# A two-layer ranking tower on one core: the first layer's weights stand in TensorE, and the features of two tiles of 128 samples are streamed past them

### What is the reference?

```python
B, F, D = 512, 27, 128
e = stack([tbl_f[ids[:, f]] for f in range(27)], axis=1)             # 512 x 27 x 128
dots = einsum('bfd,bgd->bfg', e, e)[:, TRIU_I, TRIU_J]               # 512 x 351
h = concatenate([e.reshape(B, -1), dots, dense_ctx], axis=1)         # 512 x 3823
h = maximum(h @ W_top1 + b_top1, 0.0)                                # W_top1: 3823 x 512
h = maximum(h @ W_top2 + b_top2, 0.0)                                # W_top2: 512 x 256
y = h @ W_top3                                                       # W_top3: 256 x 1
```

### What does the change do?

The roles of the two operands in the first layer are swapped. A 128x128 piece of the weights now stands in TensorE and 256 columns go past it, the same feature of two tiles of samples (`U` pairs of tiles, `PB` = 256). One feature of one pair of tiles is twelve matmuls of 256 columns, in place of twice three of 512. `h1` comes out with its outputs in the partitions, in two banks for each pair of tiles, so the transposes of `h1` go, and ReLU and split read PSUM. The second layer is turned too and ends as `h2` with outputs in partitions; bias and ReLU of its halves are one instruction of ScalarE and one of VectorE, and the third layer is two matmuls in fp32 with `W_top3` standing. Both are done twice, in place of four times. The pair blocks `z` of two tiles are multiplied together, so those of tile 2 wait for those of tile 3. The order of steps alternates between the two tiles of a pair, the banks for transposes go from three to two, the one-hot matrices are started later (two of a step), and the halves of the last tile's dots are one feature-pair apart.

```diff
@@ -7,15 +7,16 @@
 NDENSE = 16
 H1, H2 = 512, 256
 T = B // P
+U = T // 2
+PB = 2 * P
 GF = 3
 G = F // GF
 ROW_SLOTS = 6
-TR_BANKS = 3
+TR_BANKS = 2
 W_SLOTS = 5
-SPLIT_SLOTS = 6
-SM_SLOTS = 2
+EARLY_SLOTS = 2
+SPLIT_SLOTS = 3
 SCRATCH = 4096
-N = T * G
 
 
 
@@ -27,15 +28,27 @@
 
 
 
-SEQ = tuple(x for i in range(GX // 2) for x in ((0, 2 * i), (0, 2 * i + 1), (1, i)))
-SEQ = SEQ[:-1] + ((0, GX), SEQ[-1]) + tuple((1, g) for g in (4, 5, GX, 6, 7))
-SEQ += tuple((t, g) for t in (2, 3) for g in (0, 1, 2, 3, 4, 5, 6, GX, 7))
+ORDER = (0, 1, 2, 3, 4, 5, GX, 6, 7)
+STEPS = tuple((i, g) for g in range(6) for i in range(2)) + ((0, GX), (0, 6), (0, 7), (1, 6), (1, 7))
+GROUPS = tuple((u, g) for u in range(U) for g in ORDER)
+SEQ = tuple((2 * u + i, g) for u in range(U) for i, g in STEPS)
+N = len(SEQ)
+GROUP_OF = tuple(GROUPS.index((t // 2, g)) for t, g in SEQ)
+END = tuple(max(n for n in range(N) if GROUP_OF[n] == i) for i in range(len(GROUPS)))
 FIRST = tuple(min(n for n in range(N) if SEQ[n][0] == t) for t in range(T))
 LAST = tuple(max(n for n in range(N) if SEQ[n][0] == t) for t in range(T))
 GATHERS = tuple(n for n in range(N) if SEQ[n][1] != GX)
-HELD = 11
+SUMS = (0, 1, 1, 1) + (2, 1) * 5 + (1, 2, 1, 2, 2, 1) + (2, 1) * 4 + (2, 2, 2, 1, 2, 0)
+SUMMED = tuple(sum(SUMS[:n_ + 1]) for n_ in range(N))
+DOTS_AT = {LAST[t] + h + t % 2: (t, h) for t in range(T - 1) for h in range(2)}
 FIRST_HALF = 1
-BETWEEN = 3
+BETWEEN = 1
...
-SPLITS = (("t", 0), ("t", 1), ("t", 2), ("w", 0), ("w", 1), ("w", 2))
-AT_START = len(SPLITS)
-TURNS = ((0, AT_START),)
-for n_ in range((NA - 3) // 2):
-    more = (("w", 3 + 2 * n_), ("w", 4 + 2 * n_)) + ((("t", 3 + n_ // 2),) if n_ in (0, 2, 4) else ())
-    SPLITS += more
-    TURNS += ((TURNS[-1][1], TURNS[-1][1] + len(more)),)
+W_ORDER = tuple(g * GF + c for g in ORDER for c in range(GF)) + tuple(range(F, NA))
+HOT_FIRST = min(W_ORDER.index(k) for k in range(HOT0 - 1, NA))
+HI_AT_START, LO_AT_START = 6, 2
+TABLE_TURNS = {0: 2, 2: 3, 4: 4, 6: 5}
+SPLITS, TURNS, n_w = (("t", 0), ("t", 1)), (), 0
+for n_ in range(15):
+    more = (("t", TABLE_TURNS[n_]),) if n_ in TABLE_TURNS else ()
+    many = 3 if n_ > 7 else 2 - len(more)
+    more = tuple(("w", k) for k in W_ORDER[n_w:n_w + many]) + more
+    TURNS += ((len(SPLITS) if n_ else 0, len(SPLITS) + len(more)),)
+    SPLITS, n_w = SPLITS + more, n_w + many
...
 def built(n):
 
-    return min(VC + VC // 2 + 2 * (n + 1), CHUNKS)
-def looked(n):
-    return VC if n < 0 else min(VC + VC // 2 + 2 * n, CHUNKS)
...
-        emb_hi = sb("emb_hi", [P, SPLIT_SLOTS, GF, P], fp32r)
-        emb_lo = sb("emb_lo", [P, SPLIT_SLOTS, GF, P], fp32r)
-        emb_sm = sb("emb_sm", [P, SM_SLOTS, ETI])
+        emb_hi = sb("emb_hi", [P, SPLIT_SLOTS, GF, 2, P], fp32r)
+        emb_lo = sb("emb_lo", [P, SPLIT_SLOTS, GF, 2, P], fp32r)
+        emb_sm = sb("emb_sm", [P, 2, ETI])
         w_hi = sb("w_hi", [P, NA, H1], fp32r)
         w_lo = sb("w_lo", [P, NA, H1], fp32r)
...
+        h1_ps = [[bank(f"h1_ps{u}{i}") for i in range(2)] for u in range(U)]
+        h2_ps = dot_ps
+        y_ps = dot_ps[0]
...
+        def part(n, of):
+            t, g = SEQ[n]
+            slot = of[:, GROUP_OF[n] % SPLIT_SLOTS, :, :, :]
+            return slot.rearrange("p f t b -> p f (t b)") if g == GX else slot[:, :, t % 2, :]
...
-                if n >= SPLIT_SLOTS:
-                    act.wait_ge(feature_summed, GF * (n - SPLIT_SLOTS + 1))
-                nc.scalar.activation(emb_hi[:, n % SPLIT_SLOTS, :, :], values(n), ACT.Copy).then_inc(hi_ready, 1)
+                if GROUP_OF[n] >= SPLIT_SLOTS:
+                    act.wait_ge(feature_summed, GF * (GROUP_OF[n] - SPLIT_SLOTS + 1))
+                nc.scalar.activation(part(n, emb_hi), values(n), ACT.Copy).then_inc(hi_ready, 1)
...
             def copy_lookup(c):
                 act.wait_ge(ones_used, VC * (c + 1))
+                if c > 0:
+                    act.wait_ge(w_lo_ready, W_SLOTS + c)
                 nc.scalar.activation(looked_up[:, c, :], look_ps[c][:], ACT.Copy).then_inc(lookup_copied, 1)
 
-            def finish_h1(t):
...
+            def split_h1t_hi(u):
+                if u > 0:
+                    act.wait_ge(h2_done, 2 * u)
+                for i in range(2):
+                    act.wait_ge(h1_done, 2 * u + i + 1)
+                    nc.scalar.activation(h1t_hi[:, i, :], h1_ps[u][i][:], ACT.Relu).then_inc(h1t_hi_ready, 1)
+            def finish_h2(u):
+                act.wait_ge(h2_done, 2 * u + 1)
+                if u == 0:
+                    act.wait_ge(const_loaded, 16)
+                else:
+                    act.wait_ge(y_done, u)
+                    act.wait_ge(out_stored, 16 * u)
+                nc.scalar.activation(h2[:, 0, :], h2_ps[0][:, 0:PB], ACT.Relu, bias=b2_sb[:, 0:1]).then_inc(h2_ready[0], 1)
+            def finish_y(u):
+                act.wait_ge(y_done, u + 1)
+                nc.scalar.activation(y, y_ps[0:1, 0:PB], ACT.Copy).then_inc(y_ready, 1)
 
...
-            for w in w_turn(-1):
+            for w in range(HI_AT_START):
                 split_w_hi(w)
             for n in range(N):
                 sample_major(n)
                 split_hi(n)
                 for w in w_turn(n):
-                    split_w_hi(w)
-                if n == 0 or looked(n - 1) % VC == 0 and looked(n - 2) < looked(n - 1):
-                    copy_lookup(looked(n - 1) // VC - 1)
-                if after(n, 6) is not None:
-                    finish_h1(after(n, 6))
-                if after(n, 7) is not None:
-                    split_h1t_hi(after(n, 7))
+                    if w >= HI_AT_START:
+                        split_w_hi(w)
+                if n in (1, 5, 9):
+                    copy_lookup(n // 4)
+                if n == LAST[1] + 6:
+                    split_h1t_hi(0)
+                if n == LAST[1] + 7:
+                    finish_h2(0)
+                if n == LAST[1] + 8:
+                    finish_y(0)
...
+            def split_z(t):
+                if t >= 2:
+                    dve.wait_ge(h1_done, 2)
...
+                    dve.wait_ge(z_loaded[t % 2][h], 32 * (t // 2 + 1))
+                    if h == 1:
+                        dve.wait_ge(dense_loaded[t % 2], 16 * (t // 2 + 1))
+                    v = slice(2 * h, 2 * h + 2)
+                    nc.vector.tensor_copy(z_hi[:, v, t % 2, :], z[:, v, t % 2, :]).then_inc(z_hi_ready, 1)
+                    dve.wait_ge(z_hi_ready, 2 * t + h + 1)
+                    nc.vector.tensor_tensor(z_lo[:, v, t % 2, :], z[:, v, t % 2, :],
+                                            z_hi[:, v, t % 2, :].bitcast(fp32), ALU.subtract).then_inc(z_ready, 1)
+            def split_h1t_lo(u):
+                if u > 0:
+                    dve.wait_ge(h2_done, 2 * u)
+                for i in range(2):
+                    dve.wait_ge(h1t_hi_ready, 2 * u + i + 1)
+                    nc.vector.scalar_tensor_tensor(out=h1t_lo[:, i, :], in0=h1_ps[u][i][:], scalar=0.0,
+                                                   in1=h1t_hi[:, i, :].bitcast(fp32), op0=ALU.max,
+                                                   op1=ALU.subtract).then_inc(h1t_ready, 1)
+            def finish_h2(u):
+                dve.wait_ge(h2_done, 2 * u + 2)
+                if u == 0:
...
+                    dve.wait_ge(y_done, u)
+                nc.vector.tensor_scalar(out=h2[:, 1, :], in0=h2_ps[1][:, 0:PB], scalar1=b2_sb[:, 1:2], scalar2=0.0,
+                                        op0=ALU.add, op1=ALU.max).then_inc(h2_ready[1], 1)
...
-            for half in range(3):
+            for half in range(LO_AT_START):
                 for q in range(half * VC // 2, (half + 1) * VC // 2):
                     build_ones(q)
                 split_w_lo(half)
             for n in range(N):
                 split(n)
-                for w in w_turn(n) if n else range(3, w_turn(0)[-1] + 1):
...
+                if n != 1:
+                    build_some_ones(n)
+                for w in w_turn(n):
+                    if w >= LO_AT_START:
+                        split_w_lo(w)
+                if n == 1:
+                    build_some_ones(n)
+                if n == ALL_SPLIT:
+                    dve.wait_ge(w_lo_ready, len(SPLITS))
+                    nc.vector.memset(z, 0.0).then_inc(z_zeroed, 1)
+                    dve.wait_ge(z_zeroed, 1)
+                    nc.vector.memset(z[0:1, NZ - 1, :, :], 1.0).then_inc(z_zeroed, 1)
+                if n in DOTS_AT and DOTS_AT[n][1] == 1:
+                    copy_dots(DOTS_AT[n][0])
+                if n - 3 in DOTS_AT and DOTS_AT[n - 3] in ((0, 1), (1, 1)):
+                    split_z(DOTS_AT[n - 3][0])
+                if n == LAST[1] + 6:
+                    split_h1t_lo(0)
+                if n == LAST[1] + 7:
+                    finish_h2(0)
             copy_dots(T - 1)
-            split_z(T - 1, 0)
-            split_z(T - 1, 1)
-            split_h1t_lo(T - 1)
-            finish(T - 1)
```

(200 more changed lines are left out.)

174 lines of the change are left out of this document (51 added, 123 removed).

### What does the profiler show before the change?

One profiled execution on the slowest core, in us unless ns is written; L12 is line 12 of the kernel. 1 busy time (PEld: TensorE's weight loads), 2 busy tenths in 40 slices (PEclk: granted clock), 3 DMA queues, 4 the chain that ended last, 5 costly groups with the idle time before them and its releaser, 6 DMA issues.

```text
span 155.8 us, 3824 instructions
## 1 busy us (share of the span) xinstructions
PE 139.2 (89%) x1609; PEld 108.6 (70%) x1609; DVE 78.0 (50%) x148; ACT 61.8 (40%) x132; POOL 95.4 (61%) x103
## 2 busy tenths in 40 slices
PE   2699569998999999899999999999999995999672
PEld 1476347766888876688877888898778884878351
DVE  4999499889567856445114434133133324320312
ACT  3453356664597844542320332344104407200030
POOL 3777777777778877777777777777777740000000
PEclk9999968999999999999999999999999999999999
DMA  4855787768578885362112652121125610004300
GB/s 106 289 117 174 246 273 194 250 197 260 176 218 266 265 266 173 98 163 71 53 55 55 181 99 53 56 60 53 55 55 149 132 53 0 4 4 126 52 4 1
DMA packets 19911, 19.86 MB, mean 127 GB/s; under 512 B 10735, under 2 KB 13619, under 8 KB 19894
## 3 DMA queue, kind: packets, MB, share of 16 engines
q1 hardware_dynamic: 15566, 13.01, 28.1%
q0 software_dynamic: 3072, 6.30, 14.8%
q10 hardware_dynamic: 1256, 0.31, 0.9%
HBM read 17.83 MB, written 1.77 MB: 126 GB/s over the span
## 4 chain that ended last, share of the span: by engine, by line
PE 77%; DVE 9%; DMA 7%; ACT 4%; issue 2%; ACTq 0%; DVEq 0%
PE h_ps L491 48%; PE dot_ps L522 8%; PE dot_ps L481 7%; PE tr_ps L469 6%; PE h_ps L555 4%; DVE w_lo L373 3%; DMA w_raw<-tbl_dram 3%; DMA z<-scratch_dram 2%; DVE w_hi L383 2%; DMA scratch_dram<-dots 2%; DVE emb_lo L368 1%; ACT emb_sm L293 1%; DMA looked_up<-ids_t_dram 1%; PE h_ps L487 1%; ACT emb_hi L298 1%
## 5 line engine op out<-in xcount | busy, mean ns | idle before, releaser
L277 POOL DMA_INDIRECT rows<-tbl_dram,idx x96 | 94.6, 985 | 30.7 <-issue 28.4
L491 PE MATMUL h_ps<-w_hi,emb_hi 128*128 128x512 f32 x108 | 44.9, 416 | 0.3 <-DVE w_lo L373 0.3
L491 PE MATMUL h_ps<-w_hi,emb_lo 128*128 128x512 f32 x108 | 42.6, 395 | 0.0
L491 PE MATMUL h_ps<-w_lo,emb_hi 128*128 128x512 f32 x108 | 42.3, 392 | 0.0
L368 DVE TENSOR_TENSOR emb_lo<-tr_ps,emb_hi 128x384 fp32r<-128x384 f32 x32 | 17.8, 556 | 44.9 <-ACT emb_hi L298 44.8
L293 ACT ACTIVATE emb_sm<-tr_ps 128x384 f32<-128x384 f32 x32 | 17.9, 559 | 48.6 <-PE tr_ps L469 48.6
L373 DVE TENSOR_TENSOR w_lo<-w_raw,w_hi 128x512 fp32r<-128x512 f32 x39 | 25.4, 690 | 2.2 <-ACT w_hi L306 2.2
L306 ACT ACTIVATE w_hi<-w_raw 128x512 fp32r<-128x512 f32 x39 | 22.8, 632 | 8.1 <-DMA w_raw<-tbl_dram 5.3
L491 PEld LDWEIGHTS h_ps<-w_hi,emb_lo 128*128 128x128 f32 x108 | 20.3, 188 | 5.0 <-issue 0.4
L491 PEld LDWEIGHTS h_ps<-w_hi,emb_hi 128*128 128x128 f32 x108 | 20.3, 188 | 4.1 <-DVE emb_lo L368 0.7
L491 PEld LDWEIGHTS h_ps<-w_lo,emb_hi 128*128 128x128 f32 x108 | 20.4, 189 | 3.4
(11 more groups left out here) (53 smaller groups left out, 105.4 us busy)
## 6 DMA issues: line engine op xcount, KB each, us to landing
w_raw<-w_emb_dram SPq DMA_DIRECT2D x27, 256.0 KB, 3.0
w_raw<-tbl_dram SPq DMA_DIRECT2D x6, 256.0 KB, 3.5
rows<-tbl_dram,idx POOLq DMA_INDIRECT x96, 2.7
w_raw<-w_rest_dram SPq DMA_DIRECT2D x4, 256.0 KB, 3.0
scratch_dram<-dots SPq DMA_DIRECT2D x4, 176.0 KB, 2.6
w_raw<-w_dram SPq DMA_DIRECT2D x2, 256.0 KB, 3.8
scratch_dram<-dots SPq DMA_DIRECT2D x3, 112.0 KB, 2.8
scratch_dram<-dots SPq DMA_DIRECT2D x4, 80.0 KB, 2.5
```

The lines of the kernel that those rows point to most:

```text
L277: nc.gpsimd.indirect_dma_start(out=rows[:, i % ROW_SLOTS, c, :], out_offset=None, in_=tables[f][:, :], in_offset=bass.IndirectOffsetOnAxis ...
L491: return nc.tensor.matmul(h1_ps[t % 2][:], lo if m == 2 else hi, (w_lo if m == 1 else w_hi)[:, w, :], start=start and m == 0, stop=stop an ...
```

### What were the times without the change?

| what | value |
|---|---|
| median of 3 runs | 158.91 us (158.59 to 159.61) |
| the profiled execution, time and span | 157.72 us, 155.8 us |
| granted TensorE clock, mean | 0.989 |
| TensorE matmul busy (PE) | 139.2 us, 89%, 1609 instructions |
| TensorE weight load busy (PEld) | 108.6 us, 70% |
| VectorE (DVE) | 78.0 us, 50% |
| ScalarE (ACT) | 61.8 us, 40% |
| GpSimd (POOL) | 95.4 us, 61% |
| chain that ended last | PE 77%, DVE 9%, DMA 7%, ACT 4% |
| TensorE busy, 0 to 40 us | 35.5 us |
| TensorE busy, 40 to 120 us | 78.7 us |
| TensorE busy, 120 to 156 us | 28.9 us |

### What was predicted before the run?

TensorE, busy 139.2 of 155.8 us, was taken to bound the kernel; +1.5 (work) -1.7 -1.5 (idle time) was given as about -1.7 us, so 157.0 us, range 153.5 to 160.8.

### Did it help?

Change in run time: +1.6%.

| | before | changed |
|---|---|---|
| median | 158.91 us | 161.33 us (4 runs, 160.89 to 162.31) |
| ratio to before, 95% interval | | 1.0165 [1.0113, 1.0218] |
| profiled execution, time and span | 157.72, 155.8 us | 162.31, 160.5 us |
| TensorE busy | 139.2 us | 139.3 us |

The kernel became slower by about 1.65%; the prediction had 157.0 us and 160.8 us as its upper end. One number of the table before has to be mended: TensorE's busy time from 0 to 40 us was 31.6 us, not 35.5.

A forecast was written before the change was run, and what follows sets the result against it.

The forecast's parts named there:

- its idle time falls: TensorE over the kernel: waits that the change removes go, counted as -1.7 and -1.5 us in the sum.
- the wait for the low part of `h1t`: Second layer: TensorE's wait of 1.7 us goes, since two steps lie between.
- the waits at the end: End of kernel: waits for ReLU, turned copy, bias and y, some 2 us, shrink to about 0.8.
- The strongest way to the other side: First steps: VectorE's one-hot matrices and splits pace them, TensorE loses 3 to 4 us, 160.5 us; slower by over 1%: 0.27.
- TensorE's work, plus 1 to 2 us: Whole kernel: shorter matmuls and third layer add, dropped `h1` transposes subtract; work grows 1 to 2 us, summed as +1.5.
- The term of 2.3 us for shorter matmuls: Features and z: 372 pairs of 256-column matmuls at 0.236 against 0.230 us add about 2.3 us.
- The third layer, put at 1.5 us: Third layer: four added fp32 matmuls, estimated to cost TensorE 1.5 us.
- The transposes of `h1` that went: Between first and second layer: eight couples of transposes go, estimated to save TensorE 2 to 2.5 us.
- The tail: Behind the last z: 48 products of 0.118 us; 2.8 us of them is tile 2's moved work, so no addition.

### Why was the prediction wrong?

**The main cause, in one place.** GpSimd issues 96 gathers without a pause, one in 1.25 us or a little more, and TensorE cannot get ahead of their rows. The changed order gives TensorE less work ahead of each gathered group, so it waited 5.8 us for rows between 40 and 56 us, where it had waited for none; that work is done later instead. With 26 of the 96 gathers left out, the changed kernel took 157.6 us in place of 161.33, and the kernel before 157.62 in place of 158.91: the difference of 2.4 us between them was gone, as far as ratios known to 0.7 to 0.8% can show it. TensorE also waited 2.2 us ahead of the first dots for a copy that ScalarE made behind a split of weights; with three splits moved behind the copy, and all gathers, it waited for rows instead and the kernel took 161.13 and 162.75 us.

**A second part that no run separates.** In the changed kernel TensorE also stood still for 3.2 us in three gaps without a semaphore, against 0.7 us in one gap before. Two of them, 0.57 and 1.43 us, lie behind the last gather and on the chain that ended last, so in that execution they are part of the loss. No run took them away. They do not decide alone: with the gathers left out and three weight splits moved, gaps of 3.9 us were there and the changed form took 154.76 us.

**How the trace tells it.** The transposes of the 22nd gathered group start at nearly the same time in both:

```profile
93.51 0.49 PE L469 MATMUL tr_ps<-ident,rows 128*128 128x128 f32 x3
```

```profile
93.61 0.49 PE L495 MATMUL tr_ps<-ident,rows 128*128 128x128 f32 x3
```

Behind that point the kernel before has 55.2 us of TensorE work and 7.1 us of idle time, the changed one 62.6 us and 4.3 us. So 7.4 us more work is left, of which 2.8 us are won back from idle time: 4.6 us, but for 0.1 us the difference of the spans. Of the 7.4 us, 6.9 are first-layer products: the kernel before had by then done the pair products of tile 0 (12 matmuls at 0.23 us, from 72.9 us) and feature products worth 18 more matmuls of 512 columns (198 against 360 of 256 columns, 4.1 us). It had also done the second layer of tile 0 (12 matmuls in about 1.7 us, from 84.8 us) and its transposes of `h1`; what else differs behind that point nearly cancels. In the changed kernel the first pair products start at 96.7 us, since those of tile 0 wait for tile 1.

The changed kernel does not wait for rows at this point itself; its last such wait ends at 55.7 us. What shows that it cannot be much sooner is the run with the looked-up group earlier and three weight splits moved: it waited 2.2 us for the rows of this group, until 94.00 us. With the looked-up group alone earlier the group started at 92.33 us, so the gathers left 1.3 us there, and that kernel was no faster (161.68 us).

**The step that failed: "its idle time falls", by 1.7 and 1.5 us.** The prediction summed the waits that the kernel before had, and took those away that the change removes. They were removed: the wait for the low part of `h1t` is gone, the waits at the end fell from 1.9 to 0.3 us, and idle time from 120 us on fell by 2.6 us, with 2.0 us of new gaps in it. What the sum had no term for was a new wait: idle time over the whole span rose from 16.6 to 21.2 us. GpSimd, 61% busy, stood nowhere in the sum. The waits of GpSimd in the kernel before (us in total, times, longest us) show that it was never off:

```profile
POOL rows L277 <- issue: 28.4, 93, 0.3
...
POOL rows L277 <- PE tr_ps L469: 0.6, 2, 0.3
```

93 gaps of 0.3 us lie between gathers that are 0.94 us and longer, and TensorE is waited for only twice. It is one stream from 3.3 to 126.8 us, and in the changed kernel to 128.2 us. TensorE, in the changed kernel, waited once for the first rows, for 1.1 us until 10.3 us, and caught up with the stream again at 42.2 us. The Trainium skill, "GPSIMD Engine Reference", section "Key points", calls GpSimd the only option for indirect and gather DMAs; by that, the 96 gathers of this kernel cannot be moved to another engine's queue, which no run here tried.

**The strongest way to the other side** was that VectorE's one-hot matrices and splits pace the first steps, at 160.5 us. The side was right and the mechanism was not: up to 40 us TensorE idles for 7.0 us, and did for 8.4 us before. The loss lies behind that, and another engine makes it.

**TensorE's work, plus 1 to 2 us.** It is 139.3 us against 139.2 us busy. The term of 2.3 us for shorter matmuls was too large: the feature products start 0.114 us apart for 256 columns, so two take 0.228 us against 0.230 for one of 512. The Trainium skill, "TensorE: Matmul & The Clock Gate", section "Back-to-back issue gap", says that the spacing in a stream of weight loads and matmuls is set by both and gives about 131 ns for 512 columns. In this case it is 230 ns at full clock, and the measurement decides. The pair products start 0.120 us apart, so by both the term is about 0. The third layer, put at 1.5 us with no row behind it, was busy for 2.0 us. The transposes of `h1` that went had been busy for 2.5 us, the upper end of the 2 to 2.5 us they were put at. The sum itself has a slip: 158.9 less 1.7 us is 157.2, not 157.0 us.

**The tail.** That the 48 last products would be no addition, as 2.8 us of them are tile 2's work moved out of the stream ahead, held: they run from 148.5 to 154.2 us, behind features that cover the way of the dots through DRAM.

**What the form itself is worth.** With the same gathers left out and three weight splits moved behind ScalarE's copy for the dots, the changed kernel took 154.76 us, 2.9 us less than the kernel before without those gathers. With the gathers left out alone the two took the same time, and with the splits moved alone the changed kernel took 161.13 and 162.75 us. So the form can gain, and the gathers together with the splits ahead of the dots hide it. Two limits of this reading: leaving gathers out also takes 1.7 MB of DMA traffic away, so that weights may come sooner, and the kernel before was not given the move of the splits, as it had no wait there.

### What carries over to other kernels?

Before a change of order or of grouping, look for a stream that never stops, whatever its busy share: instructions at an even distance with the same small gap, and almost no wait for others. Then compare, at the same item of that stream, how much work of the bounding engine is done before and after the change; what is left behind the last item still has to be done when the stream no longer hides it. To process two tiles as one puts off everything that needs the whole pair, and a wait that is taken away in front of such a stream can be given back at its next item.

### What did the runs show of the hardware?

- A matmul of 256 columns with a new 128x128 fp32r operand each time kept up with one of 512 columns: 0.114 us against 0.230 us at a granted clock of 1.00. In the pair products it was 0.120 us.
- TensorE stood still in the middle of runs that wait for no semaphore: for 0.7 us once before, and for 1.2, 0.6 and 1.4 us in the changed kernel, 3.2 us in total, with 1971 matmuls in place of 1609. The gap of 1.4 us came back in every run of the changed form, for 1.4 to 2.0 us, always at the sixth product behind the dots of the last tile:

```profile
143.28 0.39 PE L519 MATMUL h_ps<-emb_lo,w_hi 128*128 128x256 f32 x1 [1.43 <-issue]
```

The queue of instructions moved 15 packets in place of 13 (packets, MB, share of the 16 DMA engines):

```profile
q8 instruction: 15, 0.25, 0.6%
```

In the changed kernel one of these packets moved 1.2, 1.0 and 1.1 us behind the end of the three gaps. Most packets have no gap near them. That the gaps are TensorE waiting for its instructions is a guess that fits; no run here tested it.
- The granted clock differed between executions with the same idle time. In the run with the looked-up group earlier it was 0.83 from 60 to 80 us, and in it 0.50 (1.2 GHz) from 70 to 74 us; TensorE had been busy for 1.5 of the 4 us up to 68 us. In the changed kernel's own profile it was 1.00 (2.4 GHz) from 60 to 80 us, with the same 16.3 of 20 us busy, and 1.00 from 40 to 60 us, with 14.0 us busy. So a gap does not always bring the lower clock, and what decides is not shown.
